# TensorE's per-tile products at all four group borders, and one register load for each tile

## The diff under test

The register words are laid out by tile instead of by group: five bounds and sixteen starts, 21 words, which VectorE loads once for each tile; TensorE loads the five bounds once for each tile. Of TensorE's products the keys move to the border ahead of group 3 and the values to the border ahead of the next tile's group 0; the transposed rows, sums and projection stay. VectorE's `elu_min` and `elu_sum` move to groups 0 and 1 of the next tile, and ScalarE's copy of the values and its exponential to group 0 of the next tile. Not shown is the declaration of the semaphore `m_V`, for the values alone.

```diff
--- before.py
+++ after.py
@@ -158,8 +158,9 @@
         o_ += WB * P * CK // 2
         onehot_w = xbuf[:, o_:o_ + WB * CK * HW_ // 2].bitcast(F16).rearrange("p (u k n) -> p u k n", u=WB, k=CK)
         o_ += WB * CK * HW_ // 2
-        words = xbuf[0:1, o_:o_ + NG * (2 + WB)].bitcast(I32).rearrange("a (g w) -> a g w", w=2 + WB)
-        o_ += NG * (2 + WB)
+        TW = 1 + GPT + WPT
+        words = xbuf[0:1, o_:o_ + NT * TW].bitcast(I32).rearrange("a (t w) -> a t w", w=TW)
+        o_ += NT * TW
         first_r, cnt_r, off_r = (xbuf[0:1, o_ + i * NW:o_ + (i + 1) * NW] for i in range(3))
         o_ += 3 * NW
         g_rows = [xbuf[0:1, o_ + i * NG:o_ + (i + 1) * NG] for i in range(5)]
@@ -611,13 +612,17 @@
                 mm_.then_inc(h_p, 1)
 
 
-            def keys_values(t):
+            def keys(t):
                 pe.wait_ge(m_f, t + 1)
+                for c_ in range(HALVES):
+                    mm_ = pe.matmul(psA[:, 0:D], hrowT[:, c_ * P:(c_ + 1) * P], wqkvT[:, c_, D:2 * D], start=(c_ == 0), stop=(c_ == HALVES - 1))
+                mm_.then_inc(m_P, 1)
+
+            def values(t):
                 pe.wait_ge(m_v, t + 1)
-                for ps, o in ((psA, D), (psB, 2 * D)):
-                    for c_ in range(HALVES):
-                        mm_ = pe.matmul(ps[:, 0:D], hrowT[:, c_ * P:(c_ + 1) * P], wqkvT[:, c_, o:o + D], start=(c_ == 0), stop=(c_ == HALVES - 1))
-                mm_.then_inc(m_P, 1)
+                for c_ in range(HALVES):
+                    mm_ = pe.matmul(psB[:, 0:D], hrowT[:, c_ * P:(c_ + 1) * P], wqkvT[:, c_, 2 * D:3 * D], start=(c_ == 0), stop=(c_ == HALVES - 1))
+                mm_.then_inc(m_V, 1)
 
             def key_value_sums(t, rows_=P):
                 pe.wait_ge(m_f, t + 2)
@@ -687,19 +692,23 @@
             pe.wait_ge(w_in, 16 * (3 + 3 + 2 + 3 * NX))
 
             def build(t, first=False):
+                (_, bound) = nc.values_load_multi_w_load_instructions(
+                    words[0:1, bass.ds(t, 1), 0:1 + GPT], engines=[mybir.EngineType.PE], min_val=0, max_val=NG * NS,
+                    skip_runtime_bounds_check_because="made on the chip from counts, clamped there")
                 for g in range(GPT):
-                    (_, (lo, hi)) = nc.values_load_multi_w_load_instructions(
-                        words[0:1, bass.ds(t * GPT + g, 1), 0:2], engines=[mybir.EngineType.PE], min_val=0, max_val=NG * NS,
-                        skip_runtime_bounds_check_because="made on the chip from counts, clamped there")
+                    if g == 0 and not first:
+                        values(t - 1)
                     if g == 1:
                         turn(t)
                         if not first:
                             key_value_sums(t - 1)
                     if g == 2:
                         project(0, t)
-                        keys_values(t)
+                    if g == 3:
+                        keys(t)
                     pe_lo = pe.alloc_register(f"pe_lo{nc.next_id()}")
-                    pe.reg_alu(pe_lo, lo, 0, ALU.max)
+                    pe.reg_alu(pe_lo, bound[g], 0, ALU.max)
+                    hi = bound[g + 1]
                     lo = pe.snap(pe_lo, donate=True, min_val=0, max_val=NG * NS)
                     for b in range(WB * PW):
                         pe.wait_ge(win_free[b], t * GPT + g + 1)
@@ -718,6 +727,7 @@
             build(0, True)
             with pe.Fori(1, NT) as t:
                 build(t)
+            values(NT - 1)
             key_value_sums(NT - 1, LAST)
             pe.matmul(psKV, zeros[:, 0:P], zeros[:, 0:HALVES * (P + 1)], start=False, stop=True).then_inc(m_KV, 1)
 
@@ -897,22 +907,24 @@
             act.wait_ge(cum_ready, 1)
             act.wait_ge(xn_ready, NT)
 
-            def build(t, s, before_):
+            def features(t):
+                act.wait_ge(m_V, t + 1)
+                act.wait_ge(m_KV, t + 1)
+                act.activation(vaug[:, :, 0:P], psB[:, 0:D].rearrange("p (c n) -> p c n", c=HALVES), ACT.Copy).then_inc(m_v, 1)
+                act.wait_ge(m_min, t + 1)
+                act.activation(mexp[:, :], melu[:, :], ACT.Exp).then_inc(m_exp, 1)
+
+            def build(t, s, before_, first=False):
                 act.wait_ge(h_T, t + 1)
                 act.activation(hrow[:, :], nodes[:, bass.ds(t, 1), :], ACT.Copy).then_inc(h_ready, 1)
                 act.wait_ge(a_out[s], 16 * (before_ + 1))
                 for g in range(GPT):
+                    if g == 0 and not first:
+                        features(t - 1)
                     if g == 1:
                         copy_turned(t)
                     if g == 2:
                         copy_product(t, t)
-
-                        act.wait_ge(m_P, t + 1)
-                        act.wait_ge(m_KV, t + 1)
-                        act.activation(vaug[:, :, 0:P], psB[:, 0:D].rearrange("p (c n) -> p c n", c=HALVES), ACT.Copy).then_inc(m_v, 1)
-                    if g == 3:
-                        act.wait_ge(m_min, t + 1)
-                        act.activation(mexp[:, :], melu[:, :], ACT.Exp).then_inc(m_exp, 1)
                     for b in range(WB * PW):
                         d0 = (g * WB * PW + b) * 8
                         act.wait_ge(win_ready[b], t * GPT + g + 1)
@@ -922,7 +934,11 @@
                 for b in range(WB * PW):
                     act.wait_ge(win_free[b], t * GPT + GPT + 1)
                 act.sem_inc(a_ready, 1)
-            by_two(act, build)
+            build(0, 0, 0, True)
+            with act.Fori(0, NT // 2) as i:
+                build(2 * i + 1, 1, i)
+                build(2 * i + 2, 0, i + 1)
+            features(NT - 1)
 
 
             def queries(t):
@@ -1102,9 +1118,9 @@
             c.link(dve.tensor_tensor(lo_g, hi_g, n_f, ALU.subtract))
             c.link(dve.tensor_scalar(room, n_f, -float(CK), float(EPP), ALU.mult, ALU.add))
             c.link(dve.tensor_tensor(of_group(off_r), of_group(first_r), all_of(room), ALU.min))
-            c.link(dve.tensor_copy(words[:, :, 0:1], lo_g.unsqueeze(2)))
-            c.link(dve.tensor_copy(words[:, :, 1:2], hi_g.unsqueeze(2)))
-            c.link(dve.tensor_copy(words[:, :, 2:2 + WB], of_group(off_r)))
+            c.link(dve.tensor_copy(words[:, :, 0:1], lo_g.rearrange("a (t g) -> a t g", g=GPT)[:, :, 0:1]))
+            c.link(dve.tensor_copy(words[:, :, 1:1 + GPT], hi_g.rearrange("a (t g) -> a t g", g=GPT)))
+            c.link(dve.tensor_copy(words[:, :, 1 + GPT:TW], off_r.rearrange("a (t w) -> a t w", w=WPT)))
             dve.sem_inc(cum_ready, 1)
 
             dve.wait_ge(x_in, 32)
@@ -1156,17 +1172,22 @@
                                          op0=ALU.max, op1=ALU.add).then_inc(m_f, 1)
 
 
-            def build(t, s, before_):
+            def build(t, s, before_, first=False):
+                (_, loaded) = nc.values_load_multi_w_load_instructions(
+                    words[0:1, bass.ds(t, 1), :], engines=[mybir.EngineType.DVE], min_val=0, max_val=NG * NS,
+                    skip_runtime_bounds_check_because="made on the chip from counts, clamped there")
+                bound, start = loaded[0:1 + GPT], loaded[1 + GPT:]
                 for g in range(GPT):
-                    if g == GPT - 1:
-                        elu_min(psA, t)
-                    (_, (lo, hi, *start)) = nc.values_load_multi_w_load_instructions(
-                        words[0:1, bass.ds(t * GPT + g, 1), :], engines=[mybir.EngineType.DVE], min_val=0, max_val=NG * NS,
-                        skip_runtime_bounds_check_because="made on the chip from counts, clamped there")
+                    if g == 0 and not first:
+                        elu_min(psA, t - 1)
+                    if g == 1 and not first:
+                        dve.wait_ge(m_KV, t)
+                        elu_sum(psA, t - 1)
+                    hi = bound[g + 1]
                     dve_lo = dve.alloc_register(f"dve_lo{nc.next_id()}")
-                    dve.reg_alu(dve_lo, lo, 0, ALU.max)
+                    dve.reg_alu(dve_lo, bound[g], 0, ALU.max)
                     lo = dve.snap(dve_lo, donate=True, min_val=0, max_val=NG * NS)
-                    off = [dve.snap(start[u] - lo * CK) for u in range(WB)]
+                    off = [dve.snap(start[g * WB + u] - lo * CK) for u in range(WB)]
                     with dve.Fori(lo, hi) as p:
                         for u in range(WB):
                             q_ = nc.s_assert_within(dve.snap(p * CK + off[u]), 0, EPP - CK,
@@ -1178,13 +1199,16 @@
                                 dve.tensor_scalar(onehot_w[:, u, k, :], iota_w,
                                                   w_base[:, bass.ds(t * WPT + g * WB + u, 1)], key[:, bass.ds(q_ + k, 1)],
                                                   ALU.add, ALU.is_equal).then_inc(oh_ready[u][k], 1)
-                dve.wait_ge(m_KV, t + 1)
-                elu_sum(psA, t)
                 largest(t, t)
-            by_two(dve, build)
```

(10 more changed lines are left out.)

## The computation

```python
h = h * norm_src[:, None] @ W            # first graph layer
msg = h[src]
agg = jax.ops.segment_sum(msg, dst, num_segments=h.shape[0])
...
q, k, v = jnp.split(qkv, 3, axis=-1)     # the attention branch
k = jax.nn.elu(k) + 1.0
kv = jnp.einsum('nshd,nshm->nhmd', k, v)
ksum = jnp.sum(k, axis=1)
```

## Baseline

| what | value |
|---|---|
| time, median of 3 runs | 4980.21 us (4970.73 to 4987.05) |
| profiled execution: its time, its span | 4977.19 us, 4975.6 us |
| busy over the span: PE, PE weight loads, DVE, ACT, POOL | 84%, 62%, 51%, 22%, 11% |
| granted TensorE clock, mean | 0.881 of full speed |
| one-hot matrices L1178, L1175 (DVE) | 1109.8 us, 483.1 us busy |
| products of one-hots L712 (PE) | 993.0 us busy |

### Its profile

How to read it: one execution, slowest core, us unless ns; L and a number is a source line. 1 busy time by engine, 2 the same in 40 slices (tenths; PEclk the granted TensorE clock), 3 DMA queues, 4 the chain that set the end, 5 groups by cost and what they waited for, 6 DMA issues and landing times. The chain is left out here.

```text
span 4975.6 us, 91283 instructions
## 1 busy us (share of the span) xinstructions
PE 4174.5 (84%) x27769; PEld 3092.0 (62%) x27770; DVE 2517.9 (51%) x8274; ACT 1099.3 (22%) x2360; POOL 554.3 (11%) x641
## 2 busy tenths in 40 slices
PE   4967877777777776999989999599999805999997
PEld 3923333333333333888868888499999704888886
DVE  7999887887887767111131111255555632111111
ACT  1001122222222334000020000233333301333332
POOL 1000000000000000000000000023223353222221
PEclk7588887888788877999989999799999957999998
DMA  7000011101111112333323333233333332322223
GB/s 201 0 0 25 28 52 52 52 39 52 52 49 56 52 65 91 130 142 129 142 98 137 136 135 139 90 112 113 125 112 116 118 122 59 69 54 53 53 53 79
DMA packets 135404, 420.62 MB, mean 85 GB/s; under 512 B 24373, under 2 KB 82060, under 8 KB 128730
## 3 DMA queue, kind: packets, MB, share of 16 engines
q1 hardware_dynamic: 107658, 367.41, 20.9%
q0 software_dynamic: 26816, 51.08, 4.6%
q10 hardware_dynamic: 784, 0.79, 0.1%
HBM read 292.13 MB, written 133.51 MB: 86 GB/s over the span
## 5 line engine op out<-in xcount | busy, mean ns | idle before, releaser
L752 PE MATMUL bank<-xbuf,abuf 128*128 128x256 f16 (+1 forms) x7203 | 1619.8, 274 | 19.6 <-DMA abuf<-adj 11.0
L754 PE MATMUL bank<-xbuf,abuf 128*128 128x256 f16 x7203 | 1614.9, 273 | 0.1
L712 PE MATMUL bank<-xbuf 128*128 128x392 f16 x3264 | 993.0, 401 | 192.0 <-DVE xbuf L1178 185.5
L1178 DVE TENSOR_SCALAR xbuf<-xbuf 128x392 f16<-128x392 f16 x3264 | 1109.8, 387 | 3.3 <-issue 1.0
L712 PEld LDWEIGHTS bank<-xbuf 128*128 128x128 f16 x3264 | 327.2, 104 | 810.0 <-DVE xbuf L1178 733.6
L752 PEld LDWEIGHTS bank<-xbuf,abuf 128*128 128x128 f16 x7203 | 700.2, 97 | 143.9 <-ACT xbuf L954 19.8
L754 PEld LDWEIGHTS bank<-xbuf,abuf 128*128 128x128 f16 x7203 | 699.4, 97 | 104.0 <-issue 1.0
L1175 DVE TENSOR_TENSOR xbuf<-xbuf 128x256 f16<-128x256 f16 x1632 | 483.1, 296 | 292.8 <-issue 214.6
L919 ACT ACTIVATE abuf<-bank 128x392 f16<-128x392 f32 x784 | 326.4, 502 | 1145.8 <-PE bank L716 1145.8
L825 PE MATMUL bank<-abuf,xbuf 128*128 x1696 | 429.4, 381 | 11.4 <-issue 10.0
L832 PE MATMUL bank<-xbuf,abuf 128*128 128x256 f32 x1696 | 433.7, 383 | 0.0
(11 more groups left out here) (266 smaller groups left out, 3445.2 us busy)
## 6 DMA issues: line engine op xcount, KB each, us to landing
abuf<-adj SPq DMA_DIRECT2D x147, 800.0 KB, 5.9
abuf<-adj SPq DMA_DIRECT2D x147, 768.0 KB, 4.5
adj<-abuf SPq DMA_DIRECT2D x49, 1568.0 KB, 5.2
xbuf<-in_L_ffn_W_dram POOLq DMA_DIRECT2D x16, 1024.0 KB, 7.6
routed<-blank SPq DMA_DIRECT2D x1, 14706.0 KB, 51.8
abuf<-routed SPq DMA_DIRECT2D x54, 258.0 KB, 2.7
out_dram<-sums SPq DMA_DIRECT2D x1, 6250.0 KB, 22.0
nodes<-in_x_dram SPq DMA_DIRECT2D x1, 6144.0 KB
```

The costliest lines, as they stand in the source:

```text
L712: mm_ = pe.matmul(windows[u * PW + b][:, 0:HB], onehot_lo[:, u, :, k], onehot_w[:, u, k, b * HB:(b + 1) * HB], start=False, stop=False)
L752: return pe.matmul(acc[s][:, 0:wide_], a16[:, s, h, :], x_hi[:, h, 0:wide_], start=(h == 0), stop=(h == NT - 1))
L754: return pe.matmul(acc[s][:, 0:D], a16[:, s, h, :], x_lo[:, h, :], start=False, stop=False)
L1178: dve.tensor_scalar(onehot_w[:, u, k, :], iota_w, w_base[:, bass.ds(t * WPT + g * WB + u, 1)], key[:, bass.ds(q_ + k, 1)], ALU.add, ALU.is ...
```

## Timing with the edit

Faster: a run takes 1.3% less time than it did.

The changed kernel takes 4916.11 us (median) against 4980.44 us before, a ratio of 0.987 (95% interval 0.9854 to 0.9885): 64 us faster, 1.3%.

The account below looks back on a forecast made before the run. The prediction took VectorE to set the pace of the build stage, which the later stages wait for. 55 us from TensorE's wait and 40 us from the loads made 95 us off, all on the path: 4885 us, range 4835 to 4950.

Parts of the forecast that it names:

- The spread products: Build stage, mostly group 2's border: keys and values at two other borders remove 55 of VectorE's 77.3 us waiting for TensorE.
- What the idle time belongs to: VectorE ahead of its one-hots: 212.5 us idle for its own issue, 4.3 us per tile, the exposed part of four loads' 5.6 us.
- The price of the load: VectorE's register load: about 0.22 us per word, so 21 words some 4.7 us against 5.6 us before; a gain of 40 us.
- Where the load stands: VectorE's single load, behind the two reductions at a tile's end: about 3.5 us exposed per tile, 170 us in all.
- The rival: VectorE's 21-word load at the slowest rate seen, 14 us, hidden by nothing: about 5370 us; chance of slower 0.05.

## Review

### Why the prediction was right in its range and wrong in its parts

The forecast was 4885 us (4835 to 4950) against 4980 us before; measured were 4916.11 us, a gain of 64 us. Against 4973.29 us, the median of the kernel before in the later comparisons, the gain is 57 us, and it is the sum of three effects, of which the prediction saw one at its sign. In the order in which the runs put them together: VectorE's loop with one tile for each pass instead of two, alone, brought the kernel to 4895.1 us from 4973.29 us, a gain of 78 us; the products spread over four borders brought it on to 4816.26 us, another 79 us; and the one load of 21 words in place of four loads of six brought it back to 4916.11 us, a loss of 100 us. Another order was not tried, so how far the effects share time with one another is open.

**The spread products: right, and under-sized.** The step was that TensorE's pause ahead of group 2 made VectorE wait, and that 55 of the 77.3 us would go. The pause shrank from 5.4 to 2.1 us, all but 1.7 us of the wait went, and the runs give the term 79 us of time, with 61 us less of this wait and 11 us less idle time for issue.

**What the idle time belongs to: wrong.** The prediction divided the 212.5 us of VectorE's idle time for issue by 49 tiles and held it against the length of four loads, which fitted (4.3 of 5.6 us). An average over all tiles hid what it was made of: 27 pauses over 2.5 us with 123 us in all, 23 of them where a loop body of two tiles jumped back. With the loop alone rolled to one tile the idle time fell by 85 us, the packets of VectorE's instruction queue from 128 to 11, and the loads stayed. So the loop, and not the loads, made those 85 us, and the four loads showed 2.4 us for each tile (115.8 us with the change's loop and products and the loads put back), where the prediction had 4.3 us. The Trainium skill, page "Runtime: NRT & Kernel Launch", section "Instruction fetch mechanics", says that a taken branch to code outside the window of pages that the engine holds makes it wait for a fetch. Here the trace agrees: two packets of that queue follow a jump back, and the sequencer shows no instruction for 3.6 us. A pause of 5 us is this wait, of which 1.8 to 2.4 us show, the load behind it and 0.6 us of register work: that load took 1.2 to 2.6 us, and 0.81 us in the tiles between. The forecast named neither the loop nor that the change rolls it.

**The price of the load: wrong in what it left out, and in sign.** The estimate was 0.22 us for each word, 4.7 us for 21, and a gain of 40 us. The term is a loss of 100 us. The estimate left out two things. One is where the row starts. With rows of 84 bytes one tile in four starts at a multiple of 16 bytes and its load takes 1.60 us; in the others it takes 4.73 to 7.29 us. With three unused words behind each row, so that all start there, all loads take 1.6 us and the kernel 4728.12 us; with that same table four bytes later the loads take 7.26 us at the median and the kernel 4982.38 us. The other is what runs beside the load: an unaligned load took 4.73 us, just the estimate, with no transfer beside it, and 7.25 us with the store of a tile's counts (that the store is the reason is argued from the rows, not tested). The Trainium skill, page "Runtime: NRT & Kernel Launch", section "Instruction fetch mechanics", gives about 200 ns for each register loaded, for loads that the page has coming from HBM. From SBUF that is near the unaligned loads with no transfer beside them (1.41 us for six words, 4.73 us for 21) and far from the aligned 1.60 us of 21 words, 0.076 us for each word, and the measurement decides. The loads before had the same two prices unseen: rows of 24 bytes, in turn 0.81 and 1.41 us. The minimum of 0.80 us stood in the rows that the prediction read, and for its estimate it used the median alone.

**Where the load stands: right for the place, wrong for the total.** It was expected to be little hidden. A 7.25 us load shows as 6.36 us of idle time, a 1.60 us load as 0.70 us: about 0.9 us hides behind the two reductions. Over the stage the exposed time is 228.2 us, 4.7 us for each tile, where 3.5 us was forecast. Added up, the one load is as long as the four (5.40 and 5.41 us for each tile); the four, which had four places to hide, showed 2.4 us. This difference is 112 us of idle time, and it answers to the loss of 100 us.

**The rival** was a very slow load, 14 us, hidden by nothing, and 5370 us. The direction was real, the size was not: 7.25 us, and the two other gains outweighed it. With rows of 24 words and none of the loads aligned the change is worth nothing at all, ratio 1.0015.

That the sum came out within its range was luck: a gain that was not foreseen (the loop, 78 us) met a loss that was not foreseen (the load, 100 us in place of a gain of 40 us).

### What to carry to other kernels

When a total of idle time fits an explanation on average, list its largest pieces before trusting it: 27 pauses were more than half of this one, and 23 of them stood at a loop's jump back. One load in place of four has one place to hide instead of four, so compare exposed times and not lengths. Before merging several small register loads into one, look at the address at which each row starts, and at the minimum beside the median: padding the row cost three words and was worth 188 us, three times the change itself. And a change that alters a loop's form is several changes; cost the loop apart.

### What the runs showed of the hardware that was not expected

- The time of a register load from SBUF goes by the address. From a row that starts at a multiple of 16 bytes 21 words took 1.60 us on VectorE and 5 words 0.58 us on TensorE; from other rows 4.73 to 7.30 us and 1.23 us. The times 0.306 us for one word, 0.80 us for six and 1.60 us for 21 would fit one access of about 0.27 us for four aligned words or for a single one, but that reading is argued, not shown. With no transfer beside them unaligned words took 0.235 us each in loads of six (1.41 us) and 0.225 us in a load of 21 (4.73 us).
- Loads were longer where the store of a tile's counts ran beside them: unaligned, 21 words took up to 7.30 instead of 4.73 us, and six words up to 4.0 instead of 1.41 us; aligned, six words took up to 2.6 instead of 0.81 us. No run moved the store, so the cause is argued.
- TensorE's granted clock differed between the kernels. Between 700 and 1100 us it was 0.81 of full speed before, 0.87 in the changed kernel and 0.98 with the padded rows (the number after POOL's busy time, ahead of the DMA share). Its longest wait for VectorE there was 4.3 us before, 5.0 us in the changed kernel and 0.2 us with the padded rows, so the longest pause alone does not set the order, and what does is not shown:

```profile
700.00:1100.00 400.00, 308.57 (x1386) 138.84 (x1385) 324.05 (x1209) 102.81 (x257) 0.00 (x0) 0.81 0.12 50
```

```profile
700.00:1100.00 400.00, 302.58 (x1426) 137.58 (x1424) 334.96 (x1249) 104.36 (x261) 0.00 (x0) 0.87 0.11 48
```

```profile
700.00:1100.00 400.00, 332.26 (x1633) 153.50 (x1631) 384.07 (x1432) 117.30 (x299) 0.00 (x0) 0.98 0.13 56
```

In the last of them TensorE ran 1633 matmuls in the stretch that held 1386 before, so the work of a faster VectorE did not cost clock here.
